# Ten unread products in three waits of TensorE near the end of a one-core attention and expert layer

**Profile.** One profiled execution on the slowest core, in us unless ns is written; L12 is line 12 of the kernel. 1 busy time (PEld: TensorE's weight loads), 2 busy tenths in 40 slices (PEclk: granted clock), 3 DMA queues, 4 the chain that ended last, 5 costly groups with the idle time before them and its releaser, 6 DMA issues.

```text
span 148.6 us, 3108 instructions
## 1 busy us (share of the span) xinstructions
PE 132.5 (89%) x883; PEld 107.0 (72%) x883; DVE 129.8 (87%) x574; ACT 112.2 (76%) x376; POOL 87.3 (59%) x148
## 2 busy tenths in 40 slices
PE   0989789999989999999999999999999998985470
PEld 0667567889878879887988798779878986963230
DVE  6878969989897999999999999789789898899933
ACT  3656395987978899789969996999699948664450
POOL 6320806641918595769576856788556964348552
PEclk9999999999999999999999999999999999999655
DMA  2633340000000000200020002000100010000013
GB/s 92 180 113 90 84 128 4 2 0 0 0 7 0 2 0 0 71 4 0 2 75 2 0 0 75 0 0 0 71 7 2 25 46 4 0 0 0 2 71 141
DMA packets 5266, 4.83 MB, mean 32 GB/s; under 512 B 594, under 2 KB 5250, under 8 KB 5250
## 3 DMA queue, kind: packets, MB, share of 16 engines
q1 hardware_dynamic: 5104, 4.51, 9.6%
q10 hardware_dynamic: 146, 0.13, 0.3%
HBM read 2.54 MB, written 2.10 MB: 31 GB/s over the span
## 4 chain that ended last, share of the span: by engine, by line
PE 71%; DVE 15%; ACT 5%; POOL 2%; issue 2%; DMA 2%; POOLq 1%; DVEq 0%; ACTq 0%
PE ps_s L1321 10%; PE ps_a L1341 9%; PE ps_z L1364 5%; PE ps_b L1341 4%; PE ps_a L1331 4%; PE ps_c L1341 4%; PE ps_b L1331 3%; PE ps_s L1352 2%; PE ps_c L1331 2%; PE ps_c L1310 2%; PE ps_z L1377 2%; PE ps_s L1310 2%; PE ps_d L1300 2%; PE ps_d L1298 2%; PE ps_d L1299 2%
## 5 line engine op out<-in xcount | busy, mean ns | idle before, releaser
L432 ACT ACTIVATE probs<-ps_s,neg_max 128x256 f32<-128x256 f32 x60 | 25.3, 488 | 9.7 <-DVE neg_max L669 9.6
L669 DVE TENSOR_REDUCE neg_max<-ps_s 128x2 f32<-128x512 f32 x30 | 20.3, 681 | 1.2 <-PE ps_s L1321 1.1
L1321 PE MATMUL ps_s<-qk_t 64*128 64x256 f32 x120 | 17.4, 409 | 0.0
L1341 PE MATMUL ps_a<-v_all,probs_t 128*128 128x129 f32 x120 | 16.5, 280 | 0.0
L1341 PEld LDWEIGHTS ps_a<-v_all,probs_t 128*128 128x128 f32 x120 | 14.6, 191 | 2.0 <-issue 2.0
L689 DVE SCALAR_TENSOR_TENSOR x_all<-y_all,rsy,x_all 128x128 f32<-128x128 f32 x32 | 14.0, 462 | 1.3 <-POOL rsy L294 0.7
L1321 PEld LDWEIGHTS ps_s<-qk_t 64*128 64x128 f32 x120 | 10.6, 191 | 5.0 <-issue 4.3
L279 POOL TENSOR_TENSOR turn<-qk,sin_x 128x256 f32<-128x256 f32 x15 | 11.0, 733 | 2.5 <-ACT qk L418 2.1
L282 POOL TENSOR_TENSOR qk<-qk,cos_x 128x256 f32<-128x256 f32 x15 | 11.7, 777 | 1.2
L290 POOL TENSOR_TENSOR inv_norm<-norm,power 128x4 f32<-128x4 f32 x7 | 7.2, 1027 | 8.3 <-DVE norm L738 8.3
L306 POOL TENSOR_TENSOR std<-ve,root 128x4 f32<-128x4 f32 x7 | 7.1, 1019 | 8.2 <-DVE ve L710 8.2
(11 more groups left out here) (336 smaller groups left out, 432.0 us busy)
## 6 DMA issues: line engine op xcount, KB each, us to landing
x_all<-x SPq DMA_DIRECT2D x7, 256.0 KB, 2.7
out<-x_all SPq DMA_DIRECT2D x7, 256.0 KB, 2.1
x_all<-x SPq DMA_DIRECT2D x2, 128.0 KB, 2.7
out<-x_all SPq DMA_DIRECT2D x2, 128.0 KB, 1.7
w_raw<-w_attn ACTq DMA_DIRECT2D x1, 128.0 KB, 2.7
w_raw<-w_attn SPq DMA_DIRECT2D x1, 128.0 KB, 3.0
bo_bp<-vectors SPq DMA_DIRECT2D x1, 80.0 KB, 3.3
ffn_raw<-w_ffn SPq DMA_DIRECT2D x1, 71.5 KB
```

The costliest lines, as they stand in the source:

```text
L432: last = act.activation(probs[:, u, j, :], scores_of(n, u)[:, j * T:(j + 1) * T], ACT.Exp, bias=neg_max[:, u, j:j + 1])
L669: dve.tensor_reduce(neg_max[:, u, :], scores_of(n, u)[:, :].rearrange("p (j k) -> p j k", j=TILES), AX.X, ALU.max, negate=True).then_inc(m ...
L1321: last = pe.matmul(scores_of(n, 2 * b + h)[:, j * T:(j + 1) * T], qk_t[r, b, 0, j * P:(j + 1) * P], qk_t[r, b, 1, :], start=True, stop=True)
L1341: last = pe.matmul(unit_of(n, u)[:, j * VW:(j + 1) * VW], probs_t[:, u, i, j * P:(j + 1) * P], v_all[:, at:at + VW], start=(i == 0), stop= ...
```

**Timings so far.**

| what | value |
|---|---|
| time, median of 3 runs | 150.38 us (150.36 to 150.79) |
| span of the profiled execution | 148.6 us |
| TensorE matmuls busy | 132.5 us, 89% of the span |
| VectorE busy | 129.8 us, 87% |
| ScalarE busy | 112.2 us, 76% |
| GpSimd busy | 87.3 us, 59% |
| TensorE's granted clock, last four of 40 slices | 9, 6, 5, 5 tenths |

**Task.**

```python
x = x + _layernorm(attn(_layernorm(x)))          # 16 sequences of 256 rows, 128 columns
x = x + _layernorm(ffn(_layernorm(x)))

def ffn(x):                                      # routed low-rank experts, ranks 1, 2, 4, 8
    base = x @ W.T
    proj = _l2norm(x @ Wp.T + bp)
    lw = softmax(proj @ _l2norm(sim) * scale)
    ret = where(expert == argmax(lw), lw, 0.0)   # the gate: one expert for each row
    return base + sum(ret[e] * (x @ Wd[e].T) @ Wu[e].T for e in experts)
```

**Modification.** A helper `keep_awake` multiplies the identity matrix by the 128 x 190 weights `w_z`, a given number of times, into the first 190 columns of the PSUM bank `ps_c`, which nobody reads. It is called for four products ahead of the turn of pair 6's gates (behind a wait for the second copy of the last pair's turned rows, the last reader of `ps_c` at that point), for one product between that turn and pair 6's low-rank products, and for five products between those and the turns of the last pair's gates. The second of these turns writes `ps_c` later on TensorE itself.

```diff
@@ -1409,6 +1409,10 @@
+            def keep_awake(times):
+                for _ in range(times):
+                    pe.matmul(ps_c[:, 0:ZW], ident[:, :], w_z[:, :], start=True, stop=True)
+
@@ -1556,8 +1560,12 @@
             end_project_z(0)
             end_turn_x2(1)
             end_project_z(1)
+            pe.wait_ge(x2t_out_e, 2)
+            keep_awake(4)
             turn_gated(LAST - 1, (dt_out, LAST - 1))
+            keep_awake(1)
             low_rank(LAST - 1)
+            keep_awake(5)
             end_turn_gated(0)
             end_turn_gated(1)
             end_low_rank(0)
```

**Outcome.** Run time stayed within half a per cent, down by 0.38%.

The kernel with the ten unread products takes 149.75 us (median of 5 runs, 149.59 to 149.91), the kernel before 150.45 us (median of 5, 150.36 to 150.79). The ratio is 0.9962, 95% interval 0.9951 to 0.9972: faster by 0.3 to 0.5%. The profiled execution took 149.75 us; its span is 148.0 us, before 148.6 us.

The account below looks back on a forecast made before the run. The prediction took the chain after the last gates, with TensorE's work at half clock, to set the end. Full clock frees GpSimd about 0.7 us sooner: 150.38 - 0.7 = 149.65 us, between 149.2 and 150.4.

Parts of the forecast that it names:

- the path that was forecast: Last pair's first low-rank product at full clock frees ScalarE's squares, then GpSimd about 0.7 us sooner; nearly all reaches the end.
- The condition, that filled waits keep the clock up: TensorE's waits near the end: if the clock holds, the last pair's first low-rank product takes 0.69 us, not 1.22.
- The price of the products: TensorE's waits: about 0.4 us per product; four delay their turn by 0.1 at most, five the next by perhaps 0.2.
- The size of the gain: End of the kernel: GpSimd starts about 0.7 us sooner, its four operations run back to back, nearly all reaches the end.
- the other side: Clock falls at 138.5 us anyway; five products take about 3.5 us, last gates' turns 2 us late: 152.3 us; slower 0.14.

**Why the prediction was right.**

The forecast was 149.65 us, faster, with a range of 149.2 to 150.4. Measured were 149.75 us against 150.45, ratio 0.9962 (0.9951 to 0.9972). The gain came by the path that was forecast; the price given for the case in which the clock falls was wrong.

Near the end of the kernel before TensorE has three waits: 1.5 us ahead of the turn of pair 6's gates, 0.4 us behind that turn, and 1.2 us ahead of the turns of the last pair's gates. The change puts four, one and five unread products into them.

**The main cause is TensorE's clock.** Near the end the kernel before leaves TensorE with 0.04 us of work in 1.5 us, then one turn of 0.33 us and another wait. At 138.5 us the granted clock falls from 1.00 to 0.50 (2.4 to 1.2 GHz) and stays there, so the last turns and low-rank products, which lie between the last gates and the end, run at half speed. With the ten products the clock is 1.00 through the whole of TensorE's work, and the first of the last two low-rank products takes 0.70 us instead of 1.22. Two kernels that start the last turn at the same 141.59 us show the price alone: with all ten products GpSimd starts on the last factors at 143.26 us, without the five of the third wait, and in an execution where the clock had fallen at 140.9 us, at 143.90. That is 0.64 us.

**That it is the clock and not the order of the work** is borne out by executions of one and the same kernel. Without the five products of the third wait, eight runs of the same instructions split: four at a mean granted clock of 0.981 to 0.986 took 149.74 to 149.83 us, four at 0.965 to 0.977 took 150.24 to 150.95. If the clock falls once and stays down, the mean clock and the span of a run give the point of the fall. By this estimate (for the kernel before 148.6 - 2 x 0.034 x 148.6) it is 138.5, 140.9 and 145.9 us for the profiled executions of the kernel before, the one without the five, and the one with all ten; their stretches show 138.5, 140.9 and 145.8. For the four quick runs without the five it gives 142.3 to 143.9 us, when the last low-rank products, which end near 143, were running or done, and for the four others 138.8 to 141.6, ahead of those products. With one product in the second wait and two in the third, and none in the first, a profiled execution had TensorE busy until 140.4 us and yet at half clock at the last turns; from the last turn to GpSimd's start it took 2.32 us, as long as in the kernel before.

**The condition, that filled waits keep the clock up,** was set in the forecast as an "if": none of its rows shows it. It came true in all five runs of the change (149.59 to 149.91 us, each below every run of the kernel before), but nothing in the forecast said how many products it takes, and with fewer the clock was kept in some executions only. That part was a guess that came out.

**The price of the products** was forecast as nothing on the path. That held. The five in the third wait were to run from 139.1 to 141.1 and might hold up the first turn of the last gates by 0.2 us; they ran from 139.19 to 141.07 (records of TensorE overlap in the trace), and that turn began at 140.95, before at 140.92, with VectorE 0.03 later already. A product was a little cheaper than the 0.4 us forecast: ten records, which are five products, took 1.88 us, 0.38 for each. The row that the forecast went by, four records in 0.91 us, would give 0.46.

**The size of the gain.** The forecast took the ratio of a low-rank pair at full and at half clock, both in the profile before (0.70 and 1.23 us), and gave the last pair's product 0.69 us; it took 0.70. GpSimd was to start 0.7 us sooner and started 0.62 sooner (143.26 for 143.88): 0.52 from the product, 0.12 from the turn (0.30 for 0.42), less the 0.03 by which VectorE ran later in that execution. GpSimd's four operations did run back to back, so the end moved by the same: the span from 148.6 to 148.0. The medians differ by 0.70 us; the 0.08 beyond what the profiles show is less than the spread of the runs.

**The step that failed is the price of the other side.** The forecast was that, should the clock fall at 138.5 all the same, the five products would take about 3.5 us, the turns of the last gates would start some 2 us late, and the time would be 152.3 us. No run of the whole change had the clock fall there; the nearest is the kernel without the four products of the first wait. In it the clock did fall there, and the five did hold up the last turns, to 142.42 and 142.53 us (before 140.92 and 141.56). The low-rank product behind them started 1.13 us later than before (143.05 for 141.92). But TensorE had been at work without a break since 138.46 us, and its clock was 1.00 again from 141.9: the five took 2.97 us, and the low-rank product behind them 0.70 instead of 1.22. So GpSimd started 1.13 less 0.52, or 0.61 us, later than before, and the time was 150.99 us against 150.40, ratio 1.0039 (1.0024 to 1.0054). The forecast treated the half clock as lasting to the end, and so had both the delay too long and nothing given back.

**Which of the ten are needed.** Without the one product in the wait of 0.4 us the time was 149.63 us, the same gain. Without the five of the third wait the clock is kept in some executions and lost in others (median 150.03 us). Without the four of the first wait the kernel is slower than before (150.99 us), and without the four and with two instead of the five four of ten runs have the gain (149.68 to 149.92 us) and six little or nothing of it (150.21 to 150.67). So for the gain in every run it takes the products of both long waits: the first ones to pass the point where the clock fell, the later ones to hold it over a wait that is 1.68 us long when nothing fills it.

The Trainium skill, page "TensorE: Matmul & The Clock Gate", Part 1, names two states of the clock gate, 1.2 and 2.4 GHz, and says that activity releases the throttle; the traces agree, with 1.00 and 0.50 in stretches of 0.1 us on either side of each change, and with the return between 141.8 and 141.9 us under dense products. The same part calls the number of products that run before the clock comes up "run-variable". Here it is the fall that varies from run to run: eight runs of the kernel without the five products had mean clocks from 0.965 to 0.986.

**What to carry to other kernels.**

Where a chain of small steps between engines ends a kernel, look at the granted clock of TensorE there and not only at its busy share: a few short waits near the end can put the last products at half speed, and in a stretch that sets the end all of that is paid. Unread products in otherwise idle time can hold the clock; fill the long waits only, size them at the full clock so that they end when the awaited data comes, and begin ahead of the first wait that loses it, since the same five products started after the fall ran longer (2.97 us instead of 1.88) and blocked what they were to help. Time such a kernel over several runs and read the clock of each one, as a filling that is too thin holds it in some and not in others.

**What the runs showed of the hardware.**

In the kernel before the clock fell after a wait of only 1.5 us that was broken by a turn of 0.33 us and followed by a wait of 0.37 us, 2.2 us after the dense work had ended (136.34 to 138.5). Without the products of the third wait it fell at 140.9, 1.6 us after the low-rank pair's end.

The point of the fall isn't a constant of the work. Two kernels without the first four products, one with five and one with two in the third wait, give TensorE the same instructions up to 140.4 us. In the profiled execution of the one the clock fell just ahead of 138.5 us, at the start of the low-rank pair, which took 1.22 us; in that of the other the pair took 0.70 us, and the clock fell between 139.3 and 139.4, while TensorE was working on unread products.

With all ten the mean clock still varied from 0.988 to 0.996 between runs, with times of 149.59 to 149.91 us, the shortest at the lowest clock. In the profile the clock falls only behind TensorE's last work (at 145.8 us, work ended at 142.95); the lowest mean clock, 0.988 of a span of 147.8 us, puts the fall of that run at 144.3 by the estimate above, behind it too.
